# Causal masks of the probabilities on GpSimd instead of VectorE, in an attention and FFN layer on eight cores

### Which function is being tuned?

```python
def attention(x, wq, wk, wv, wo):
    q, k, v = x @ wq, x @ wk, x @ wv            # split into heads
    q, k = rope(q), rope(k)                     # rotary embedding
    k, v = repeat(k, 4), repeat(v, 4)
    scores = einsum('bhqd,bhkd->bhqk', q, k) / 8
    scores = where(causal, scores, -inf)
    probs = softmax(scores)
    return einsum('bhqk,bhkd->bhqd', probs, v) @ wo

def ffn(x, gate_w, gate_scale, up_w, up_scale, down_w, down_scale):
    deq = lambda w, s: (w - 128.0) * s[:, None]
    h = silu(x @ deq(gate_w, gate_scale).T) * (x @ deq(up_w, up_scale).T)
    return h @ deq(down_w, down_scale).T

x = x + layernorm(attention(layernorm(x)))
x = x + layernorm(ffn(layernorm(x)))
```

### Which lines change?

The multiplications by the mask move from VectorE's program to GpSimd's, unchanged in form. GpSimd's transfers of query weights, output weights and the first FFN weights, which stood in front of one another with only their own waits, are now issued at fixed steps between the masks: the load of group g six steps after the last projection slot of group g-2 begins.

```diff
@@ pool_program
-    for g in range(NG):
+    def wq_load(g):
         if g >= 2:
             e.wait_ge(s.q_mm, (g - 1) * NP)
         e.dma_start(out=c.wq[g % 2], in_=c.wq_p[g]).then_inc(s.wq_in[g % 2], 16)
...
-    e.wait_ge(s.q_mm, NG * NP)
-    for k in range(2, 4):
-        e.dma_start(out=c.wo[k], in_=c.wo_p[k]).then_inc(s.wo_inB, 16)
...
+    def masks(i):
+        st = i % 9
+        if not STEP_MASKS[st]:
+            return
+        e.wait_ge(s.exp_done, i + 1)
+        for first, dist, n in STEP_MASKS[st]:
+            view = c.pview(i % PS, first, dist, n)
+            ins = e.tensor_tensor(out=view, in0=view,
+                                  in1=c.mask_s[:, None, :].broadcast_to((128, n, 64)), op=OP.mult)
+        ins.then_inc(s.mask_done, 1)
+
+    for g in range(3):
+        wq_load(g)
+    e.wait_ge(s.const_in, 96)
+    for i in range(NST):
+        masks(i)
+        for g in range(3, NG):
+            if i == q_slot(g - 2, NP - 1) + 6:
+                wq_load(g)
+        if i == q_slot(NG - 1, NP - 1) + 6:
+            wo_load()
@@ dve_program
-    def masks(i):
...
     for i in range(-QOFF, NST + LAG + 1):
-        if 1 <= i <= NST:
-            masks(i - 1)
```

More of the change, by code:

```diff
@@ L345, in pool_program, with wo_load @@
                 e.dma_start(out=c.wo[k], in_=c.wo_p[k]).then_inc(s.wo_inA, 16)
-    e.wait_ge(s.q_mm, NG * NP)
-    for k in range(2, 4):
-        e.dma_start(out=c.wo[k], in_=c.wo_p[k]).then_inc(s.wo_inB, 16)
-    e.dma_start(out=c.wg[0], in_=c.wg_p[0]).then_inc(s.w_in[0], 16)
-    e.dma_start(out=c.wu[0], in_=c.wu_p[0]).then_inc(s.w_in[0], 16)
+    def wo_load():
+        e.wait_ge(s.q_mm, NG * NP)
+        for k in range(2, 4):
+            e.dma_start(out=c.wo[k], in_=c.wo_p[k]).then_inc(s.wo_inB, 16)
+        e.dma_start(out=c.wg[0], in_=c.wg_p[0]).then_inc(s.w_in[0], 16)
+        e.dma_start(out=c.wu[0], in_=c.wu_p[0]).then_inc(s.w_in[0], 16)
+    def masks(i):
[18 more added lines that the diff above has]
+            wo_load()
     e.wait_ge(s.s_mm, NST)
```

### Where does the old version spend its time?

How to read it: one execution, slowest core, us unless ns; L and a number is a source line. 1 busy time by engine, 2 the same in 40 slices (tenths; PEclk the granted TensorE clock), 3 DMA queues, 4 the chain that set the end, 5 groups by cost and what they waited for, 6 DMA issues and landing times.

```text
span 2096.2 us, 28845 instructions; the slowest of 8 cores (2087.4 to 2096.2 us)
## 1 busy us (share of the span) xinstructions
PE 1976.2 (94%) x10500; PEld 975.9 (47%) x10500; DVE 765.0 (36%) x1737; ACT 575.4 (27%) x803; POOL 150.7 (7%) x218
## 2 busy tenths in 40 slices
PE   1799899999989999999999999999999999999977
PEld 0355666666534444444444444444444444444433
DVE  5686766666526832121211212112122102031215
ACT  1354498889982210101101010110101000000003
POOL 1000000000000011111111111011110000000000
PEclk9899999999999999999999999999999999999989
DMA  9330151110346455555455554555445645455475
GB/s 194 123 121 21 21 101 31 33 22 22 51 73 160 141 86 76 81 80 74 72 77 81 80 73 72 79 81 79 72 72 80 107 74 81 72 79 76 75 201 161
DMA packets 39800, 175.82 MB, mean 84 GB/s; under 512 B 4560, under 2 KB 4944, under 8 KB 32880
## 3 DMA queue, kind: packets, MB, share of 16 engines
q0 software_dynamic: 30592, 121.71, 38.5%
q1 hardware_dynamic: 9072, 52.25, 8.2%
HBM read 278.81 MB, written 16.78 MB: 141 GB/s over the span
## 4 chain that ended last, share of the span: by engine, by line
PE 84%; DVE 5%; ACT 4%; issue 3%; DMA 3%; DVEq 0%; SPq 0%; ACTq 0%; POOLq 0%
PE ps L633 21%; PE ps L610 21%; PE ps L600 21%; PE ps L570 5%; PE ps L512 3%; PE ps L532 3%; ACT slab L752 3%; PE ps L461 3%; PE ps L412 3%; PE ps L402 2%; DMA mask_s<-mask 1%; DMA slab<-xb 1%; DMA slab<-wd_p 1%; ACT ps L760 1%; DVE stat L850 1%
## 5 line engine op out<-in xcount | busy, mean ns | idle before, releaser
L600 PE MATMUL ps<-slab 128*128 128x512 bf16 x2048 | 462.9, 379 | 0.0
L610 PE MATMUL ps<-slab 128*128 128x512 bf16 x2048 | 462.9, 379 | 0.0
L633 PE MATMUL ps<-slab 128*128 128x512 bf16 x2048 | 444.3, 380 | 14.9 <-DVE slab L1011 14.9
L1066 DVE SCALAR_TENSOR_TENSOR slab<-ps,slab 128x512 bf16<-128x512 f32 x128 | 96.2, 752 | 699.5 <-PE ps L610 698.8
L633 PEld LDWEIGHTS ps<-slab 128*128 128x128 bf16 x2048 | 200.8, 98 | 258.2 <-issue 18.0
L610 PEld LDWEIGHTS ps<-slab 128*128 128x128 bf16 x2048 | 200.4, 98 | 241.3
L600 PEld LDWEIGHTS ps<-slab 128*128 128x128 bf16 x2048 | 200.3, 98 | 241.5
L808 ACT ACTIVATE slab<-ps,slab 128x512 bf16<-128x512 f32 x128 | 88.0, 687 | 782.8 <-PE ps L600 782.8
L752 ACT ACTIVATE slab<-ps 128x1024 bf16<-128x1024 f32 (+1 forms) x288 | 272.3, 975 | 34.1 <-PE ps L512 29.0
L1011 DVE TENSOR_SCALAR slab<-slab 128x2048 bf16<-128x2048 bf16 x192 | 126.1, 690 | 285.7 <-DMA slab<-wd_p 274.3
L512 PE MATMUL ps<-slab 65*128 65x512 bf16 (+7 forms) x768 | 166.1, 318 | 18.1 <-ACT slab L752 17.6
(11 more groups left out here) (92 smaller groups left out, 1091.3 us busy)
## 6 DMA issues: line engine op xcount, KB each, us to landing
slab<-wg_p POOLq DMA_DIRECT2D x64, 512.0 KB, 7.3
slab<-wu_p POOLq DMA_DIRECT2D x64, 512.0 KB, 9.4
slab<-wd_p POOLq DMA_DIRECT2D x64, 512.0 KB, 6.2
slab<-xb SPq DMA_DIRECT2D x16, 1024.0 KB, 5.9
slab<-wq_p POOLq DMA_DIRECT2D x8, 1024.0 KB, 9.1
slab<-wo_p POOLq DMA_DIRECT2D x4, 2048.0 KB, 26.3
slab<-xown SPq DMA_DIRECT2D x8, 1024.0 KB, 9.5
x2scr<-slab SPq DMA_DIRECT2D x8, 1024.0 KB, 6.2
```

What stands on the lines that cost most here:

```text
L600: ins = e.matmul(bank(c, hf * 4 + ib % 2), c.wg[ib % WS][:, dm * 128:(dm + 1) * 128], c.ln3[:, dm * 1024 + hf * 512:dm * 1024 + (hf + 1) * ...
L610: ins = e.matmul(bank(c, hf * 4 + 2 + ib % 2), c.wu[ib % WS][:, dm * 128:(dm + 1) * 128], c.ln3[:, dm * 1024 + hf * 512:dm * 1024 + (hf + ...
L633: return e.matmul(bank(c, DBANK[tt]), c.hdn[:, ic * 1024 + tt * 128:ic * 1024 + (tt + 1) * 128], c.wd[(hq * 16 + ic // 4) % DS][:, (ic % 4 ...
L1066: e.scalar_tensor_tensor(out=c.hdn[:, ib * 1024 + hf * 512:ib * 1024 + (hf + 1) * 512], in0=bank(c, hf * 4 + 2 + ib % 2), scalar=c.usc_s[: ...
```

### How fast was the old version?

| engine | busy us of the span | share |
|---|---|---|
| TensorE matmuls (PE) | 1976.2 | 94% |
| TensorE weight load (PEld) | 975.9 | 47% |
| VectorE (DVE) | 765.0 | 36% |
| ScalarE (ACT) | 575.4 | 27% |
| GpSimd (POOL) | 150.7 | 7% |

### What happened to the run time?

The kernel needs nearly the same time, 0.4% less.

The kernel after takes 2086.84 us (median of 5 runs, 2086.07 to 2087.75 us) against 2095.2 us before: a ratio of 0.996 with a 95% interval of 0.9944 to 0.9976, so 8.4 us less, a small gain that is clear of noise. In some executions of an eight-core program the cores of one die run at a lower clock and longer, so the experiments are also compared by the length of a stage in which the clock row shows 1.00, as the median of eight cores.

A forecast was written before the change was run, and what follows sets the result against it. It took TensorE as nearly full where attention and query projections overlap, with ScalarE setting the pace from 580 us. 2095.2 - 5 (waits saved) + 1 = 2091 us, with 2084 to 2108 us for 8 in 10.

The forecast's parts named there:

- That VectorE is not the bottleneck and only its lateness costs: Attention beside query projections, 237 to 620 us: TensorE nearly full, VectorE busy 26 to 27 of 40 us, masks queueing behind rotations.
- up to 9.9 us of waits for masks would go: TensorE's waits for masks queued on VectorE, 21 in all: moving 320 multiplications to GpSimd removes up to 9.9 us.
- half of them would come back as waits for ScalarE, leaving 5 us: TensorE, busy 230 of 240 us from 300 to 540: removed waits often reappear for ScalarE, so about half, 5 us, counts.
- GpSimd would take 0.5 us or so for a multiplication, and nothing would then wait: Masks on GpSimd: no row gave their time; at 0.5 us or so each, nothing waits.
- the loads between the masks would cost at most 2 us: Weight loads issued between GpSimd's masks: each holds the engine about 0.5 us, 7 or so times, costing at most 2 us.
- a step has 1.5 us of room for its masks: Between a step's exponential and its values matmuls, read at 566 us: 1.5 us for one or two multiplications.
- The strongest way to a slower time: First two steps of 32 heads: GpSimd at about 1 us per multiplication overruns 64 times, 32 us more, about 2127 us.

### Why was the prediction right, and where it was thin?

**The main cause.** The gain comes from masks that no longer queue on VectorE behind long pieces of other work. In the kernel before, a rotation of a query tile holds VectorE for some 2.4 us on end; masks behind it came late, and TensorE waited 9.9 us for them in 21 places. Two runs show the cause. With the masks on GpSimd, but the same 320 multiplications carried out on VectorE as well, into a spare tile, the stage from the first scores to the last projection took 318.9 us, against 324.5 us before and 317.0 us after: 5.6 of 7.5 us were won though VectorE had more to do than before (busy 245.8 us of that stage on one core, against 212.5 us on one core before). With the masks left on VectorE and only the rotation cut in two, so that masks come between its halves, the stage took 317.8 us and the kernel 2088.4 us, against 2086.8 us after: nearly the whole gain without GpSimd, and with every transfer issued as before.

**That VectorE is not the bottleneck and only its lateness costs** was right. Its freed time is the smaller part. In a kernel without any masks, 320 spare multiplications on VectorE lengthened the stage from 316.7 to 318.3 us, by 1.6 us; on one core its projections then waited 1.5 us for copies of queries.

**That up to 9.9 us of waits for masks would go** was right: one wait of 0.4 us was left on the profiled core.

**That half of them would come back as waits for ScalarE, leaving 5 us,** was the term that was mis-sized. As a count of waits it came true: on one core the waits for masks in the stage fell by 8.5 us, and the scores waited 10.5 us for exponentials, against 5.5 us before. That leaves 3.5 us, yet the stage lost 7.5 us and the kernel 8.4 us. So the waits of the matmul rows were only part of what the late masks cost. The weight loads of the values matmuls stood idle 17.6 us before with no row that ended it, and 0.8 us after. Most of the remainder shows as busy time of TensorE, 309.0 us before and 305.7 us after for as many matmuls, whose ends are modelled. No matmul got shorter (a projection took 272 ns in both kernels), so they lay over one another more. Why they did, and so where these 3.2 us come from, no run here isolated: it stays open. The 2086.8 us lie inside the range from 2084 to 2108 us around the forecast of 2091 us, and the gain of 8.4 us was twice the one forecast, 4 us: the range was right with some luck, as the term behind it was half of what was measured.

**That GpSimd would take 0.5 us or so for a multiplication, and nothing would then wait,** was assumed, as no row had its time, and it held: 0.43 us for 128 columns and 0.32 us for 64. The Trainium skill, page "GPSIMD Engine Reference", section 3.1, puts a two-input elementwise loop on this engine at about 2.6 cycles per element and a 2048-element float32 add at about twice VectorE's time. The trace agrees with the factor (0.425 against 0.215 us). An estimate from its two shapes alone, 432 and 315 ns in the mean, is (432 - 315) / 64 = 1.8 ns per bf16 element and some 0.2 us of fixed time.

**That the loads between the masks would cost at most 2 us** was right: 0.4 us, behind four transfers in a row that held GpSimd 2.2 us.

**That a step has 1.5 us of room for its masks** was too narrow for most of the stage. It had been read at 566 us, where ScalarE sets the pace. With every multiplication on GpSimd doubled, so that a step with two of them needs 1.5 to 1.7 us (an estimate from 0.43 and 0.32 us each), the stage up to the last projection grew by only 0.4 us, to 317.4 us. TensorE waited 0.3 us for masks in it, and 4.1 us behind it, where the room is narrower. The kernel took 2089.2 us. **The strongest way to a slower time**, GpSimd at about 1 us a multiplication with 32 us lost, did not happen, and by that run even 0.85 us per multiplication costs some 2 us (2089.2 against 2086.8 us) and not tens. What 1 us or more would cost was not run.

### What carries over to other kernels?

An engine that is far from full can still hold up the one that is: look at who waits for it, and at what stands in front of the late instruction in its program. Before moving short, urgent work to another engine, try to cut the long, patient piece in front of it; here that gave nearly the same (2088.4 against 2086.8 us). A shift of one stage against another also reorders the queue of the engine that serves both: one step more between scores and values took the masks' waits away and put 12.3 us of waits for query copies in their place, and the kernel became 6 us slower.

### What did the runs show of the hardware that was not expected?

GpSimd's multiplications slow some of VectorE's instructions and not others. The square of the queries, both inputs in SBUF (the engines' buffer on the chip), took 292 ns before, 399 ns with the masks on GpSimd and 293 ns with the masks left out. The row of the kernel before:

```profile
L917 DVE TENSOR_TENSOR eye_f<-slab 128x256 bf16<-128x256 bf16 x64 | 18.7, 292 | 7.1 <-DVE slab L875 0.5
```

The products of the rotation, with one input in PSUM (where the matmuls write their results), stayed at 279 to 288 ns, and the reduction, with one input, at 420 ns. The Trainium skill, page "SBUF — State Buffer", section "Who interferes with whom", says that a VectorE instruction with two SBUF inputs contends with a GpSimd instruction that reads SBUF, while one with at most one SBUF input does not, outside the 2-port modes; the trace agrees in all three. It was plainest where both engines multiplied right behind the same exponential: 320 spare multiplications on VectorE, both inputs in SBUF, took 290 ns in the mean beside GpSimd's masks and 211 ns without them. It did not strike each time: the rotation's difference and sum, also with both inputs in SBUF, kept their medians (293 and 284 ns) with the masks on GpSimd, and only their longest rose, from 294 and 292 ns to 414 and 515 ns. The cost in time stayed small: with that spare load the stage took 318.9 us with GpSimd's masks and 318.3 us without.

The idle time of TensorE's matmul rows was not what late operands cost. With the masks moved, their waits fell by a net 3.5 us (8.5 us of waits for masks went, 5.0 us for exponentials came) and the stage by 7.5 us. With the values one step later and the masks on VectorE it went the other way: on core 3 TensorE's idle time in the stage rose from 15.5 to 24.3 us, by 8.8 us, and the stage by only 6.7 us (324.6 to 331.3 us). In both cases the rest was busy time, which became shorter. The idle time of the weight loads is no measure either: it fell by 13.2 us where the stage fell by 7.5 us. What they did show was the place: in front of the values matmuls it went from 17.6 to 0.8 us.
